# A limit of four on gathers under way in a graph kernel

## The edit

The three semaphores of the gathers become four, used in turn by column. From the fifth gather on, GpSimd waits before each one until the gather four columns earlier has landed. VectorE waits, before each part, on all four semaphores for as many columns as the part needs.

```diff
+IN_FLIGHT = 4
-        kept_in = [sem(f"kept_in{b}") for b in range(len(KEPT))]
+        kept_in = [sem(f"kept_in{n}") for n in range(IN_FLIGHT)]
             pool.wait_ge(idx_ready, 1)
-            for (lo, hi), landed_in in zip(KEPT, kept_in):
-                for c in range(lo, hi):
-                    pool.indirect_dma_start(out=kept[:, c:c + 1], out_offset=None, in_=adj_flat,
-                                            in_offset=bass.IndirectOffsetOnAxis(ap=at_idx[:, c:c + 1], axis=0)).then_inc(landed_in, 16)
+            for c in range(EC):
+                if c >= IN_FLIGHT:
+                    pool.wait_ge(kept_in[c % IN_FLIGHT], 16 * (c // IN_FLIGHT))
+                pool.indirect_dma_start(out=kept[:, c:c + 1], out_offset=None, in_=adj_flat,
+                                        in_offset=bass.IndirectOffsetOnAxis(ap=at_idx[:, c:c + 1], axis=0)).then_inc(kept_in[c % IN_FLIGHT], 16)
             pool.wait_ge(xt_lo, C)
                 lo, hi = KEPT[b]
-                dve.wait_ge(kept_in[b], 16 * (hi - lo))
+                for n, landed_in in enumerate(kept_in):
+                    dve.wait_ge(landed_in, 16 * len(range(n, hi, IN_FLIGHT)))
```

## The program it belongs to

```python
# x (1354, 512), adj (1354, 1354) of zeros and ones, pairs (10000, 2)
q = (x[sub] @ Wq.T + bq).reshape(-1, 8, 64)
k = (x[obj] @ Wk.T + bk).reshape(-1, 8, 64)
att = ((q * k).sum(-1) / 8).T
scores = zeros((8, n, n)).at[:, sub, obj].set(att)
scores = where((1 - adj).astype(bool), -inf, scores)
scores[:, diagonal] = 1e-07
x = layernorm(x + softmax(scores, axis=2).mean(0) @ x)

a = (adj + adj.T) / 2 + eye                 # adjacent_mat
dinv = a.sum(axis=1) ** -0.5
y = adj @ (dinv[:, None] * a * dinv[None, :])
x = layernorm(x + y @ x)
```

## The kernel as it stood

| what | value |
| --- | --- |
| time, median of 3 | 291.35 us (290.96 to 291.85) |
| the profiled execution | 292.38 us, span 290.5 us |
| TensorE matmul busy | 199.0 us (68%), 881 matmuls |
| VectorE busy | 132.8 us (46%) |
| ScalarE busy | 87.2 us (30%) |
| GpSimd busy | 84.1 us (29%) |
| chain that ended last | TensorE 64%, issue 25%, VectorE 6% |
| line 755, TensorE idle before its matmuls | 69.2 us, of it 68.9 us issue |

### Profiler output for the unedited kernel

One profiled execution on the slowest core, in us unless ns is written; L12 is line 12 of the kernel. 1 busy time (PEld: TensorE's weight loads), 2 busy tenths in 40 slices (PEclk: granted clock), 3 DMA queues, 4 the chain that ended last, 5 costly groups with the idle time before them and its releaser, 6 DMA issues.

```text
span 290.5 us, 3015 instructions
## 1 busy us (share of the span) xinstructions
PE 199.0 (68%) x881; PEld 86.2 (30%) x881; DVE 132.8 (46%) x337; ACT 87.2 (30%) x135; POOL 84.1 (29%) x98
## 2 busy tenths in 40 slices
PE   0069112212212215999999999999998999999991
PEld 0024000000000000444444444744443444444440
DVE  6987665400000000029856848451266643549532
ACT  4067573000000000049864353201131221216322
POOL 5777777777777730000000000033000100000000
PEclk9999855555555555799999999789999999999997
DMA  5999997570000000000899350015000190003211
GB/s 194 359 375 364 305 395 274 158 292 0 0 0 0 0 0 0 0 0 0 261 348 367 123 187 0 2 36 160 0 3 1 62 359 2 0 2 146 108 72 57
DMA packets 17089, 36.44 MB, mean 125 GB/s; under 512 B 4066, under 2 KB 4192, under 8 KB 17074
## 3 DMA queue, kind: packets, MB, share of 16 engines
q1 hardware_dynamic: 14066, 34.55, 33.7%
q0 software_dynamic: 3008, 1.72, 2.5%
HBM read 23.84 MB, written 12.41 MB: 125 GB/s over the span
## 4 chain that ended last, share of the span: by engine, by line
PE 64%; issue 25%; DVE 6%; DMA 2%; ACT 1%; DVEq 0%
PE ps L755 32%; PE ps L719 10%; PE ps L731 8%; PE ps L789 7%; PE ps L849 2%; DVE peak L1045 2%; DMA xs<-in_x 2%; PE ps L967 2%; PE ps L806 2%; PE ps L838 1%; ACT xs L708 1%; PE ps L843 0%; PE ps L888 0%; DVEq L410 0%; DVE work L1516 0%
## 5 line engine op out<-in xcount | busy, mean ns | idle before, releaser
L755 PE MATMUL ps<-terms,at 128*128 (+1 forms) x242 | 68.6, 425 | 69.2 <-issue 68.9
L509 POOL DMA_INDIRECT kept<-in_adj_t,at_idx x79 | 76.4, 967 | 25.5 <-issue 23.8
L755 PEld LDWEIGHTS ps<-terms,at 128*128 (+1 forms) x242 | 24.5, 102 | 113.1 <-issue 91.5
L1151 DVE SCALAR_TENSOR_TENSOR xs<-xs,ratio,u 128x512 f32<-128x512 f32 x11 | 7.6, 748 | 65.4 <-ACT u L604 65.3
L789 PE MATMUL ps<-terms,bm 128*128 128x512 f16 x132 | 32.9, 403 | 0.0
L604 ACT ACTIVATE u<-ps,scale 128x512 f32<-128x512 f32 x11 | 6.7, 695 | 82.6 <-PE ps L755 82.6
L520 POOL DMA_INDIRECT xs<-in_x,first_i x2 | 1.9, 946 | 88.8 <-DVE first_i L1246 88.5
L755 PE MATMUL ps<-terms,bm 128*128 (+1 forms) x110 | 23.9, 379 | 0.0
L719 PE MATMUL ps<-stage,at 128*128 128x512 f16 x96 | 22.0, 379 | 0.0
L731 PE MATMUL ps<-stage,at 128*128 128x512 f16 x80 | 18.1, 379 | 0.0
L789 PEld LDWEIGHTS ps<-terms,bm 128*128 128x128 f16 x132 | 13.3, 103 | 15.9 <-issue 3.3
(11 more groups left out here) (223 smaller groups left out, 237.0 us busy)
## 6 DMA issues: line engine op xcount, KB each, us to landing
work<-in_adj SPq DMA_DIRECT2D x6, 677.0 KB
bm_rows<-bm SPq DMA_DIRECT2D x10, 352.0 KB
bm<-in_adj_t SPq DMA_DIRECT2D x5, 677.0 KB
u<-in_adj_t SPq DMA_DIRECT2D x4, 677.0 KB
stage<-in_adj SPq DMA_DIRECT2D x4, 677.0 KB
u_rows<-u SPq DMA_DIRECT2D x10, 257.5 KB
x_rows<-xs SPq DMA_DIRECT2D x10, 256.0 KB
xs<-x_rows SPq DMA_DIRECT2D x10, 256.0 KB
```

What stands on the lines that cost most here:

```text
L509: pool.indirect_dma_start(out=kept[:, c:c + 1], out_offset=None, in_=adj_flat, in_offset=bass.IndirectOffsetOnAxis(ap=at_idx[:, c:c + 1], ...
L755: m = pe.matmul(ps[:, bank_of(i), :], matrix[:, bass.ds(k, 1), i * P:(i + 1) * P].rearrange("p o n -> p (o n)"), terms[:, s, bass.ds(k, 1) ...
L1151: dve.scalar_tensor_tensor(xs[:, i, :], xs[:, i, :], ratio[:, i:i + 1], u[:, i, 0:H], ALU.mult, ALU.add).then_inc(v_step, 1)
```

## A guess before measuring

The prediction took TensorE being fed slowly, not data, as the bound from about 29 to 115 us. Last mask at 120 us plus 106 us behind it gives 226 us, plus some 6 us for a stall: 232 us, range 214 to 294 us.

## Timing with the edit

Change in run time: -19.6%.

The changed kernel takes 236.11 us (median of 10 runs, 232.46 to 242.70) against 291.64 us (median of 10, 290.13 to 292.15). The ratio is 0.804 with a 95% interval of 0.8003 to 0.8077; it leaves out disturbed runs, so it is not quite the quotient of the two medians. The profiled execution took 236.87 us, with a span of 235.0 us.

The account below looks back on a forecast made before the run.

Parts of the forecast that it names:

- The crawl as a backlog, not a load effect: TensorE, about 29 to 115 us: gathers fill something faster than it drains; 19 matmuls in 52 us, slow after the last gather.
- Where the limit binds: Gathers under full load traffic: one lands per 1.3 us against 1.2 issued, so more than four are under way.
- The size of the drain: 79 gathers, drained at 115 us: about 110/79 = 1.4 us each.
- The forecast pace: Gathers under the limit of four: 1.35 to 1.6 us each, near or above the 1.4 us drain.
- The last gather: End of the gathers on GpSimd: expected near 115 us, where the last one started at 103.8 us before.
- The last mask: Last mask of entries, behind the gathers: moves from 184.3 us to about 120 us.
- The 106 us behind the mask: From the last mask of entries to the kernel's end: 106 us that stay as they were.
- The stall for which 6 us were set aside: A stall that returns once the loads are over: some 6 us added to 226 us.
- The two first products: First two products on TensorE: expected to end near 80 us, with no backlog before 50 us.
- strongest way to a slower kernel: TensorE crawls whenever gathers are issued; stretching them 8 us stretches the crawl: about 299 us; chance of slower 0.22.
- way to an unchanged kernel: The limit on gathers hardly binds, so nothing changes; chance of a time within 0.3% 0.16.

Follow-up runs that it names:

- run 197: Not a run label: "run" is a verb, 197 counts TensorE's matmuls from 52 to 104 us with a 128x256 write behind each gather, no limit; 238.80 us.

## Looking back

### Why the prediction was right

**The main cause.** The gathers of the kernel before were issued at 1.27 us each, and that pace made the other engines crawl: from 52 to 104 us TensorE ran 19 matmuls. The limit of four slowed them to 1.63 us each up to 92 us, and TensorE ran 196 in the same stretch. With no limit at all, but a small write on GpSimd behind each gather that brought the pace to 1.63 us, the kernel took 238.8 us; with a limit of eight, which held nothing back, it took 292.9 us. The change itself took 236.1 us against 291.6 us.

**The crawl as a backlog, not a load effect: right.** The prediction read it from two things: TensorE ran at full speed for 11 us with gathers already going, and it was still slow some 10 us after the last one. Both came back in the changed kernel, where gathers ran at 1.25 us each from 92.5 us on, small matmuls slowed from about 0.08 us to as much as 2.1 us each after 119 us, and sped up again at 128 us, 4 us after the last gather started. With the gathers moved behind the loads the crawl was there too, with two gathers under way and no other traffic, and the kernel took 303.2 us. The late start, the late end and the dependence on the pace are what a backlog would give; no row shows the backlog itself.

**Where the limit binds: right, but not from the rows that it named.** The prediction said that more than four gathers are under way while the loads run, since they land every 1.3 us and are issued every 1.2 us. Those rows show a lag of less than one gather in 12 us, not a number under way. The trace of the kernel before has four under way at 29 us (20 started, 511 packets moved, at 32 each, where the prediction reckoned 31), so a limit of four is at the edge of binding. In the changed kernel 17 of 75 waits held GpSimd, 18.9 us in all, the last at 79.7 us. These waits alone would have given a pace of about 1.51 us (an estimate: 14 us over 54 gathers on top of 1.25 us each); the other 6 us came from gathers that took longer themselves, which the prediction did not foresee. That the two together were enough is in part luck.

**The size of the drain: too quick.** The prediction took 110 us over 79 gathers, about 1.4 us each, as the time in which one drains. (Its 1.26 us from one gather to the next divides by 79 where 78 gaps lie between the starts; it is 1.27 us, which changes nothing.) At a pace of 1.44 us the kernel still crawled and took 274.3 us; at 1.63 us it did not crawl. So in this kernel the drain, if it is one fixed time, lies between the two. The 1.4 us assumed that all was drained evenly from the first gather on, and that the crawl ended only when nothing was left; no run tests either. The forecast pace of 1.35 to 1.6 us was too quick as well (1.63 us measured), and the two errors went against each other: had the limit given only some 1.4 us, the gain would have been a third to two fifths of what it was, going by the 274.3 us (median) and 268.1 us (fastest) at 1.44 us.

**The sum.** The last gather was put near 115 us and started at 123.9 us. The last mask was put 5 us behind it and started 7.0 us behind it, at 130.9 us. The 106 us behind the mask measured 104.1 us. The stall for which 6 us were set aside did return, but ahead of the mask, where VectorE stood for 10.0 us, and nothing of it was left to add behind. So gathers 9 us later than forecast and 6 us counted for a stall that did not come on top nearly cancelled: 232 us forecast, 236.1 us measured. That the two are so close is in part luck. The two first products, put at 80 us, had all but their last ten matmuls done at 94 us, still ahead of the gathers.

**The other sides.** The prediction's strongest way to a slower kernel was that TensorE crawls whenever gathers are issued at all. At 1.63 us each the same 79 gathers let TensorE run 197 matmuls from 52 to 104 us, which rules that out. Its way to an unchanged kernel, a limit that hardly binds, is what the limit of eight showed: 292.9 us.

**What stays open.** No run shows what fills. It does not go by the entries: with 64 instead of 128 in each gather, the kernel took 292.5 us, with the same 19 matmuls from 52 to 104 us and the same 3008 packets, so it can go by the gather or by the packet. The DMA queues of the kind "instruction" moved no packet from 52 to 130 us in the kernel before, so traffic of theirs is not what the engines crawled behind. Every execution timed here has a span and a granted clock on record, so it was recorded as it ran; whether the recording takes part in the crawl, no run shows. The Trainium skill (DMA: Bandwidth & Descriptors, "Why a DMA increments its semaphore by 16 and not by 1") states that for a DMA issued by GpSimd all 16 DMA engines post their increment, whatever the shape. The same number of packets at half the entries agrees with a fixed part of that kind, but it does not show that this part is what fills.

### What to carry to other kernels

When several engines idle on "issue" with short, regular gaps while GpSimd issues many small gathers, and the idling begins late and outlasts them, read the pace of the gathers and slow it before looking at data or at order. In this kernel a limit on the number under way slowed them only while something else made landings slow; a short piece of work on GpSimd behind each gather slowed them everywhere, and its few runs lay closer together (four from 237.6 to 239.3 us, against ten from 232.5 to 242.7 us). Try the pace in steps: 1.44 us each gave back 17.6 us by the median and 23.7 us in the fastest run, 1.63 us each gave back 53 us, though its last gather came 15 us later than at 1.44 us.

### What the runs showed of the hardware

- Gathers in a row at 1.25 to 1.28 us each slow the other engines after a time: TensorE after some 24 us of gathers in the kernel before, after 14 us when they began at 54 us beside busy engines. A weight load and a matmul then took mostly 2.8 us together, with gaps in steps of about 0.7 us (0.81, 1.51, 2.21, 2.91 us), in the kernel before.
- It holds up the waiting for other engines as well: with the gathers behind the loads, ScalarE stood for 74.5 us in one piece, the last 59 us of it after the product that it needed had ended, and TensorE for 53.4 us behind it.
- TensorE's granted clock was 0.50, the lower of its two levels (1.2 GHz), from 52 to 104 us of the kernel before, where it ran one matmul every 2.7 us, and 1.00 from 29 to 52 us in the changed kernel, where matmuls ran without gaps.
- A gather of 64 entries took as long to issue as one of 128, within 5% (0.903 and 0.947 us).
- The row of a gather ends well before its data can be used: the one for the 64th column ran from 103.72 to 104.66 us in the changed kernel, and the mask that needs it started at 106.12 us. The Trainium skill (Perfetto Trace Analysis, "DMA Instruction — SWDGE (GPSIMD)") states that such a row ends when the descriptors are written and not when the data has moved; the trace agrees.
